# A first tile table over seven batches instead of six, in a layer that sorts tokens by expert pair

## The chip, the core and the metric

The kernel runs on one core of one Trainium2 chip. The metric is the device time of one execution in microseconds (us); three runs of the kernel before gave 473.03, 474.17 and 475.4. Five engines work from queues of their own and wait for each other by semaphores: TensorE (PE; its weight loads are listed as PEld), VectorE (DVE), ScalarE (ACT), GpSimd (POOL) and SyncE (SP, which here only issues DMAs).

## The reference, cut to what matters

```python
x = x + attn(layernorm(x))          # 8 batches x 1024 tokens x 128 features, fp32
x = x + moe(layernorm(x))
# attn: layernorm, spiral convolution along the 1024 tokens, + x; layernorm, silu MLP 128 -> 512 -> 128, + x
# moe, per token:
top, idx = top_k(x @ router_w.T, 2)             # 8 experts, two are chosen
p = softmax(top)
out = sum over both of p * (gelu(x @ w1[e].T + b1[e]) @ w2[e].T + b2[e])     # 128 -> 256 -> 128
```

## The kernel before, in words

**First part, a pipeline over batches.** `iteration(i)` exists once for each engine, for i = 0 to 7 (`LAST` is 7). In it TensorE runs the MLP of batch i in four quarters (`mlp_up(i, c)`, `mlp_down(i, c)`), and the other engines prepare later batches. Beside that stands the routing of earlier ones. For batch i-1: `x2_sum` and `x2_stats` (VectorE), `x2_scales` (GpSimd), `x2_norm` (ScalarE, eight activations into the tile `rows`), `xm_turn` (TensorE, eight transposes into `turn_p`), `xm_copy` (ScalarE) and `route` (TensorE, router logits into `route_p`). For batch i-2: `choose` (VectorE, 17 small instructions that pick two experts for each token), `probabilities` (ScalarE), `place` (TensorE, counts a position for each token), `positions` (VectorE) and `sort_rows` (GpSimd): eight indirect DMAs that scatter the batch's 1024 rows to `sorted_rows` in device memory, ordered by pair of experts. There are 28 pairs, each with a region of its own.

**The tile table.** A tile is 128 sorted rows of one pair, and there are 91 tiles. Which rows a tile has is written into `table` by a chain that goes back and forth between TensorE (`tile_counts`, `tile_sums`, `tile_facts`) and VectorE (`tile_numbers`, `tile_windows`, `tile_table`). The chain runs twice. Stage 0 counts the first `EARLY_BATCHES` batches and fills the first `EARLY` tiles, all of them full, so that they can start before the last batches are sorted; stage 1 fills the rest. Before the change `EARLY_BATCHES` is 6 and `EARLY` is 20, and stage 0 runs within `iteration(7)`, where TensorE waits for the finished table before it goes on to `xm_turn(6)`.

**Second part, the tile loop**, also written once for each engine, over steps s from -3 to 90. In step s TensorE does `tile_up(s+1)`, `tile_turn(s+3)` (a transpose into `xt_p`) and `tile_down(s)`; ScalarE does `gelu(s+1)`, `x_copy(s+3)` and `weights(s+3)` (copies the two experts' weights into a ring); VectorE does the two biases of tile s+1 and adds the two experts of tile s; GpSimd stores tile s by an indirect DMA. SP loads tile s (`tile(s)`) when result s-7 is there. It loads tile 0 only when the batches of stage 0 are scattered, and tile `EARLY` only when all are. The biases of a tile also wait until the store of four tiles before has landed (`out_id`, four buffers).

The class `Tail` says in which step each engine does what is left of the routing. Before the change that is: for batch 6 `choose`, `place`, `positions` and `sort_rows`; for batch 7 everything from `x2_norm` on; and stage 1 of the table.

Of the kernel before, what the change touches and what calls it, by code (L numbers as in the profile page):

```python
# [48 lines left out]

EARLY_BATCHES = 6  # L50
EARLY = (EARLY_BATCHES * LENGTH - NP * (TILE - 1)) // TILE
# [10 lines left out]
def block_moe_kernel(nc, x, cols, w1, w2, b2, router, mw1, mw2, out):  # L62
# [13 lines left out]
    with ctx, nc.allow_low_precision(reason="counts of at most 64 are whole in bf16"):  # L76
# [284 lines left out]
        def live_tile(s):  # L361
            return 0 <= s < TILES
# [7 lines left out]
        class Tail:  # L370


            norm = 0
            choose_sixth = 0
            place_sixth = 1
            tanh_sixth = 1
            positions_sixth = 2
            turn = 1
            evict = 2
            logits = 3  # L380
            choose = 3
            tanh = 4
            place = 5
            positions = 5
            counts = 5
            sums = 6
            facts = 7

        def both_experts(packed):
# [53 lines left out]
        def _(pool):  # L443
# [136 lines left out]
            x0_scales(2)  # L580
            for i in range(LAST + 1):
                iteration(i)

            def store(s):

                pool.wait_ge(s_o, s + 1)
                k = s % OUTS
                g.indirect_dma_start(out_rows, bass.IndirectOffsetOnAxis(out_id[k][:, :], 0), result[k][:, :], None,  # L588
                                     bounds_check=TOKENS - 1, oob_is_err=False).then_inc(s_put[k], 16)

            x2_scales(LAST)
            for s in range(TILES + 1):
                if live_tile(s - 1):
                    store(s - 1)
                if Tail.positions_sixth <= s < Tail.positions_sixth + 4:
                    k = 2 * (s - Tail.positions_sixth)
                    sort_rows(LAST - 1, range(k, k + 2))
                if Tail.positions < s <= Tail.positions + TPB:
                    k = s - Tail.positions - 1
                    sort_rows(LAST, range(k, k + 1))  # L600
# [3 lines left out]
        def _(a):  # L604
# [142 lines left out]
            a.wait_ge(s_b1, 1)  # L747
            for i in range(0, LAST + 1):
                iteration(i)
            load_table(ACT.Gelu, 1)  # L750

# [25 lines left out]

            packed_a = [[a.alloc_register(f"packed_a{q}{k}") for k in range(GROUP)] for q in range(2)]
            for s in range(-3, TILES):
                if live_tile(s + 1):  # L780
                    gelu(s + 1)
                if live_tile(s + 3):
                    x_copy(s + 3)
                    weights(s + 3)
                if s == Tail.norm:
                    x2_norm(LAST)
                if s == Tail.tanh_sixth:
                    probabilities(LAST - 1)
                if s == Tail.evict:
                    xm_copy(LAST)  # L790
                if s == Tail.tanh:
                    probabilities(LAST)
# [3 lines left out]
        def _(pe):  # L796
# [93 lines left out]
            def tile_counts(stage):  # L890
                b = EARLY_BATCHES if stage == 0 else BATCHES
                pe.wait_ge(s_chosen, b)
                if stage == 0:
                    pe.wait_ge(s_xmt, b - 1)
                else:
                    pe.wait_ge(s_xmt, BATCHES)
                t.matmul(count_p, before[b % 2][:, :], ones_b[:, 0:1], start=True, stop=True)\
                    .then_inc(s_tc, 1)
# [11 lines left out]
            def iteration(i):  # L910
# [16 lines left out]
                if live(chosen_b):  # L927
                    place(chosen_b)
                    if chosen_b == EARLY_BATCHES - 1:
                        tile_counts(0)  # L930
                if live(i):
                    mlp_down(i, 1)
                    if chosen_b == EARLY_BATCHES - 1:
                        tile_sums(0)
                if live(b0):
                    if chosen_b == EARLY_BATCHES - 1:
                        tile_facts(0)
                        pe.wait_ge(s_table, 1)
                    xm_turn(b0)
# [33 lines left out]
            pe.wait_ge(s_folded, 6)  # L973
            for i in range(0, LAST + 1):
                iteration(i)

            def tile_up(s):
# [42 lines left out]
            for s in range(-3, TILES):  # L1020
# [6 lines left out]
                if live_tile(s + 1):  # L1027
                    at[s + 1] = experts_of(s + 1)
                if s == Tail.place_sixth:
                    place(LAST - 1)  # L1030
                if s == Tail.turn:
                    xm_turn(LAST)
                if s == Tail.logits:
# [12 lines left out]
        def _(v):  # L1046
# [121 lines left out]

            def choose(b):

# [3 lines left out]
                chain(d.tensor_tensor(scored[:, :, :], scored[:, :, :], wide(order[:, :, :]), ALU.mult))  # L1174
                chain(d.tensor_reduce(pick1[:, :, :], scored[:, :, :], AX, ALU.max))
                chain(d.tensor_tensor(first[:, :, :], scored[:, :, :], wide(pick1[:, :, :]), ALU.is_equal))
                chain(d.scalar_tensor_tensor(out=masked[:, :, :], in0=first[:, :, :], scalar=-LARGE, in1=logit_p,
# [3 lines left out]
                chain(d.tensor_tensor(scored[:, :, :], scored[:, :, :], wide(order[:, :, :]), ALU.mult))  # L1181
                chain(d.tensor_reduce(pick2[:, :, :], scored[:, :, :], AX, ALU.max))
                d.tensor_tensor(best[:, :, :], best[:, :, :], runner[:, :, :], ALU.subtract)
                d.tensor_tensor(first_low[:, :, :], pick1[:, :, :], pick2[:, :, :], ALU.is_gt)
# [7 lines left out]
                if b == 0:  # L1192
                    d.tensor_copy(before[1][:, :], in_batch[:, :]).then_inc(s_chosen, 1)
                else:
                    if b == LAST:
                        v.wait_ge(s_tc, 1)
                    d.tensor_tensor(before[(b + 1) % 2][:, :], before[b % 2][:, :], in_batch[:, :], ALU.add)\
                        .then_inc(s_chosen, 1)

            def positions(b):  # L1200
# [73 lines left out]
            def iteration(i):  # L1274
# [20 lines left out]
                if live(b2):  # L1295
                    scans(b2, rotated)
                if chosen_b == EARLY_BATCHES - 1:
                    tile_numbers(0)
                    tile_windows(0)
                    tile_table(0)  # L1300
                if live(b1):
# [120 lines left out]
            pair_facts()  # L1422
            for i in range(1, LAST + 1):
                iteration(i)

            def experts_of(s):
# [44 lines left out]
            v.wait_ge(s_folded, 6)  # L1471
            x2_sum(LAST)
            x2_stats(LAST)
            for s in range(-1, TILES):
# [6 lines left out]
                if live_tile(s + 1):  # L1481
                    second_bias(s + 1)
                if s == Tail.choose_sixth:
                    choose(LAST - 1)
                if s == Tail.positions_sixth:
                    positions(LAST - 1)
                if s == Tail.choose:
                    choose(LAST)
                if s == Tail.positions:
# [40 lines left out]
```

## Time and profile before

| | before |
|---|---|
| median of 3 runs | 474.17 us (473.03 to 475.4) |
| the profiled execution | 473.91 us, of which the span on the core is 472.1 us |
| mean granted TensorE clock | 0.94 |
| PE, DVE, ACT, POOL busy | 81%, 76%, 68%, 57% of the span |
| the chain that ended last | PE 47%, DVE 26%, ACT 6%, issue 6%, POOL 3%, DMA 2% |

Busy shares are means over parts with different limits: in the tile loop's steady part TensorE is busy without a gap, while around the change of parts (about 240 to 330 us) every engine waits at times. So the timeline of that stretch is what has to be read.

### The profile page before, as it was taken

What the parts mean: (1) busy time and instruction counts of PE and PEld (TensorE: products, weight loads), DVE (VectorE), ACT (ScalarE), POOL (GpSimd) and SP (SyncE); (2) the same over time, 40 slices, a digit from 0 to 9 for tenths busy, and PEclk for the clock granted to TensorE, in tenths of its full rate; (3) what the DMA queues carried; (4) which work ended last, traced back from release to release, by engine and by line L of the source; (5) the groups of instructions that cost most, each with busy time, mean ns of one, the idle gap of its engine ahead of it and who ended that gap; (6) DMA issues with size and microseconds to landing.
All of it is one profiled execution on the core that took longest, in us unless ns stands there. A gap on an engine that the chain in (4) does not pass through costs nothing.

```text
span 472.1 us, 11387 instructions
## 1 busy us (share of the span) xinstructions
PE 382.5 (81%) x2812; PEld 341.4 (72%) x2812; DVE 357.4 (76%) x1329; ACT 321.9 (68%) x773; POOL 269.2 (57%) x331
## 2 busy tenths in 40 slices
PE   1274179979888889897978698949999999999990
PEld 1232168677767768686857597949999999999990
DVE  7999989988999999995451659645777777677770
ACT  4882387888878889767443844735777777777750
POOL 6970737454888887575552237773544555555441
PEclk9997569999999999999988889997999999999996
DMA  7649000000020202020214023433333333333200
GB/s 254 189 150 320 12 1 1 1 1 2 13 83 7 90 12 85 1 95 25 73 47 139 22 67 123 142 99 102 104 99 94 103 109 106 101 108 109 77 4 0
DMA packets 33283, 37.42 MB, mean 79 GB/s; under 512 B 5254, under 2 KB 29331, under 8 KB 33092
## 3 DMA queue, kind: packets, MB, share of 16 engines
q1 hardware_dynamic: 27236, 23.56, 17.2%
q0 software_dynamic: 5984, 13.13, 8.0%
q8 instruction: 26, 0.43, 0.4%
q14 instruction: 37, 0.30, 0.2%
HBM read 19.52 MB, written 18.92 MB: 81 GB/s over the span
## 4 chain that ended last, share of the span: by engine, by line
PE 47%; DVE 26%; ACT 6%; issue 6%; POOL 3%; DMA 2%; DVEq 0%; POOLq 0%; ACTq 0%; SPq 0%
PE up_p L985 15%; PE down_p L1002 7%; PE up_p L1002 7%; PE down_p L829 5%; DVE stats L1088 4%; PE turn_p L801 4%; ACT rows L658 3%; DVE work L1152 2%; ACT work L631 2%; DVE work L1150 2%; PE route_p L867 2%; PE down_p L994 2%; DVE mom L1094 2%; POOL scale L542 1%; DVE work L1118 1%
## 5 line engine op out<-in xcount | busy, mean ns | idle before, releaser
L588 POOL DMA_INDIRECT out<-result,out_id x91 | 89.7, 986 | 84.3 <-DVE result L1466 58.7
L985 PE MATMUL up_p<-xt,work 128*128 128x128 f32 x728 | 99.3, 281 | 1.0 <-ACT work L775 0.8
L560 POOL DMA_INDIRECT sorted_rows<-rows,pos x64 | 77.2, 1207 | 40.0 <-DVE pos L1207 22.6
L985 PEld LDWEIGHTS up_p<-xt,work 128*128 128x128 f32 x728 | 91.0, 196 | 1.8 <-issue 1.4
L760 ACT ACTIVATE hid_t<-up_p 128x512 f32<-128x512 f32 x91 | 54.3, 597 | 53.3 <-PE up_p L985 53.2
L775 ACT ACTIVATE work<-mw_c 128x256 f32 x182 | 65.7, 415 | 1.0 <-issue 0.8
L829 PEld LDWEIGHTS down_p<-w_sb,work 128*128 128x128 f32 x512 | 60.8, 193 | 5.1 <-issue 4.8
L829 PE MATMUL down_p<-w_sb,work 128*128 128x128 f32 x512 | 63.6, 278 | 0.0
L801 PE MATMUL turn_p<-ident,work 128*128 128x128 f32 x192 | 28.8, 299 | 29.9 <-ACT work L644 11.2
L618 ACT ACTIVATE work<-up_p,b_all 128x512 f32<-128x512 f32 x64 | 41.4, 681 | 16.7 <-PE up_p L815 16.6
L1002 PE MATMUL down_p<-mw_sb,hid_t 128*128 x368 | 50.1, 280 | 0.6 <-ACT hid_t L760 0.6
L801 PEld LDWEIGHTS turn_p<-ident,work 128*128 128x128 f32 x192 | 24.3, 155 | 35.7 <-ACT work L644 11.6
L1002 PE MATMUL up_p<-mw_sb,hid_t 128*128 x360 | 48.7, 279 | 0.4 <-DVE result L1466 0.4
L1002 PEld LDWEIGHTS down_p<-mw_sb,hid_t 128*128 128x128 f32 x368 | 46.3, 197 | 1.0 <-issue 1.0
L1002 PEld LDWEIGHTS up_p<-mw_sb,hid_t 128*128 128x128 f32 x360 | 44.5, 195 | 0.7 <-issue 0.6
L631 ACT ACTIVATE work<-work,shift,scale 128x128 f32<-128x128 f32 x64 | 25.5, 481 | 26.3 <-POOL shift L543 26.3
L755 ACT ACTIVATE xt<-down_p,one_col 128x128 f32<-128x128 f32 x91 | 33.0, 363 | 10.1 <-PE down_p L994 10.1
L1442 DVE SCALAR_TENSOR_TENSOR biased<-b_all,tin 128x128 f32<-128x128 f32 x91 | 32.1, 353 | 9.7 <-issue 9.7
L1449 DVE SCALAR_TENSOR_TENSOR biased<-b_all,tin,biased 128x128 f32<-128x128 f32 x91 | 32.0, 351 | 3.1 <-issue 1.1
L813 PE MATMUL up_p<-h_lo,w_hi 128*128 128x512 f32 x64 | 29.0, 453 | 3.8 <-DVE h_lo L1164 3.0
L1460 DVE SCALAR_TENSOR_TENSOR biased<-up_p,tin,biased 128x128 f32<-128x128 f32 x45 | 15.8, 350 | 20.6 <-PE up_p L1002 20.4
L994 PE MATMUL down_p<-ident,tin 128*128 128x128 f32 x91 | 25.5, 280 | 7.2 <-DMA tin<-sorted_rows 5.0
(237 smaller groups left out, 771.1 us busy)
## 6 DMA issues: line engine op xcount, KB each, us to landing
tin<-sorted_rows SPq DMA_DIRECT2D x91, 136.0 KB, 2.2
resid<-in_x SPq DMA_DIRECT2D x8, 512.0 KB, 3.8
sorted_rows<-zeros SPq DMA_DIRECT2D x29, 136.0 KB, 2.3
out<-result,out_id POOLq DMA_INDIRECT x91
work<-in_mw SPq DMA_DIRECT2D x1, 1024.0 KB, 6.3
sorted_rows<-rows,pos POOLq DMA_INDIRECT x64, 2.5
work<-in_w SPq DMA_DIRECT2D x1, 256.0 KB
w_sb<-in_w SPq DMA_DIRECT2D x1, 256.0 KB
```

Source lines behind the costliest of these rows:

```text
L560: g.indirect_dma_start(sorted_dram, bass.IndirectOffsetOnAxis(pos[b % 2][:, j:j + 1], 0), rows[b % ROWBUFS][:, j, :], None).then_inc(s_sor ...
L588: g.indirect_dma_start(out_rows, bass.IndirectOffsetOnAxis(out_id[k][:, :], 0), result[k][:, :], None, bounds_check=TOKENS - 1, oob_is_err ...
L618: s_.activation(half(silu[c % 2], h), up_p[k % 3][:, :], ACT.Silu, bias=b1_all[:, c:c + 1])\
L631: last = s_.activation(h2[:, j, :], x1[b % 2][:, j, :], ACT.Identity, bias=shift1[:, j:j + 1], scale=scale1[:, j:j + 1])
L755: s_.activation(xt[s % 2][:, :], xt_p, ACT.Identity, bias=one_col[:, :]).then_inc(s_xs, 1)
L760: s_.activation(hid_t[s % 2][:, :], mid_p[s % 2][:, :], ACT.Gelu).then_inc(s_gelu, 1)
L775: last = s_.activation(ring[s % RING][:, k * EF:(k + 1) * EF], mw1_c[:, bass.ds(at[k], EF)], ACT.Copy)
L801: last = t.transpose(turn_p[:, j * TILE:(j + 1) * TILE], src(j), ident[:, :])
L829: last = t.matmul(down_p[:, j * D:(j + 1) * D], silu[c % 2][:, j * TILE:(j + 1) * TILE], w2_sb[:, c, :], start=False, stop=c == FC - 1, sk ...
L985: last = t.matmul(mid_p[s % 2][:, c * TILE:(c + 1) * TILE], ring[s % RING][:, c * 128:(c + 1) * 128], xt[s % 2][:, :], start=True, stop=True)
L994: t.transpose(xt_p, tin[s % INS][:, 0:D], ident[:, :]).then_inc(s_xt, 1)
L1002: last = t.matmul(y_p[s % 2][:, e * D:(e + 1) * D], hid_t[s % 2][:, c * 128:(c + 1) * 128], mw2_sb[:, bass.ds(at, D)], start=c % EC == 0, ...
```

## The change

`EARLY_BATCHES` becomes 7, so that `EARLY` is (7 x 1024 - 28 x 127) // 128 = 28. Iteration 7 is written out for each engine. TensorE, VectorE and GpSimd choose, place and scatter batch 6 in it, and stage 0 of the table comes behind that. TensorE's `xm_turn(7)`, ScalarE's `x2_norm(7)` and `xm_copy(7)` and VectorE's `x2_sum(7)` and `x2_stats(7)` stand ahead of the tile loop. Of batch 7, `route` now stands in step -1, `choose` in three parts in steps 0 to 2, and its eight scatters behind the stores of tiles 6, 8, ... 20 (before: behind each store from tile 5 on).

```diff
-EARLY_BATCHES = 6
+EARLY_BATCHES = 7
...
         class Tail:
-            norm = 0
-            choose_sixth = 0
-            place_sixth = 1
-            tanh_sixth = 1
-            positions_sixth = 2
-            turn = 1
-            evict = 2
-            logits = 3
-            choose = 3
+            logits = -1
+            choose = 0
             tanh = 4
-            place = 5
+            place = 4
             positions = 5
             counts = 5
             sums = 6
             facts = 7
+            sort = 6
+            apart = 2
...
# GpSimd
-            for i in range(LAST + 1):
+            for i in range(LAST):
                 iteration(i)
+            x2_scales(LAST - 1)
+            sort_rows(LAST - 2, range(TPB))
+            sort_rows(LAST - 1, range(TPB))
+            x2_scales(LAST)
...
-            x2_scales(LAST)
-            for s in range(TILES + 1):
-                if live_tile(s - 1):
-                    store(s - 1)
-                if Tail.positions_sixth <= s < Tail.positions_sixth + 4:
-                    k = 2 * (s - Tail.positions_sixth)
-                    sort_rows(LAST - 1, range(k, k + 2))
-                if Tail.positions < s <= Tail.positions + TPB:
-                    k = s - Tail.positions - 1
+            for s in range(TILES):
+                store(s)
+                k, rest = divmod(s - Tail.sort, Tail.apart)
+                if 0 <= k < TPB and rest == 0:
                     sort_rows(LAST, range(k, k + 1))
...
# ScalarE
+            silu_act(LAST, 0)
+            silu_act(LAST, 1)
+            x2_norm(LAST - 1)
+            silu_act(LAST, 2)
+            xm_copy(LAST - 1)
+            silu_act(LAST, 3)
+            probabilities(LAST - 2)
+            a.wait_ge(s_prob, LAST - 1)
+            probabilities(LAST - 1)
             load_table(ACT.Gelu, 1)
...
+            for s in range(3):
+                weights(s)
+            x2_norm(LAST)
+            xm_copy(LAST)
             for s in range(-3, TILES):
...
# TensorE
+            mlp_up(LAST, 0)
+            mlp_up(LAST, 1)
+            mlp_down(LAST, 0)
+            mlp_up(LAST, 2)
+            place(LAST - 2)
+            xm_turn(LAST - 1)
+            mlp_down(LAST, 1)
+            mlp_up(LAST, 3)
+            route(LAST - 1)
+            mlp_down(LAST, 2)
+            mlp_down(LAST, 3)
+            place(LAST - 1)
+            tile_counts(0)
+            tile_sums(0)
+            tile_facts(0)
+            xm_turn(LAST)
...
# VectorE
+            x2_sum(LAST - 1)
+            x2_stats(LAST - 1)
+            choose(LAST - 2)
+            positions(LAST - 2)
+            choose(LAST - 1)
+            x2_sum(LAST)
+            positions(LAST - 1)
+            tile_numbers(0)
+            x2_stats(LAST)
+            tile_windows(0)
+            tile_table(0)
...
-                if s == Tail.choose:
-                    choose(LAST)
+                if Tail.choose <= s < Tail.choose + 3:
+                    choose(LAST, s - Tail.choose)
```

GpSimd's queue at the end of the first part, before (`rows2` holds batch 5, `rows0` batch 6, `rows1` batch 7; `mom2` and `scale2` belong to `x2_scales`, here of batch 7):

```order
L560 DMA sorted_rows<-rows2,pos1 233088x272 x8
L548 TENSOR_TENSOR tmp<-mom2,neg_one 128x8
L549 TENSOR_TENSOR tmp<-mom2,eps 128x8
L550 TENSOR_TENSOR scale2<-tmp,neg_half 128x8
L551 TENSOR_TENSOR shift2<-tmp,scale2 128x8
L588 DMA out<-result0,out_id0 8192x128
L588 DMA out<-result1,out_id1 8192x128
L560 DMA sorted_rows<-rows0,pos0 233088x272 x2
```

The same place of GpSimd's queue in the change:

```order
L556 DMA sorted_rows<-rows2,pos1 233088x272 x8
L556 DMA sorted_rows<-rows0,pos0 233088x272 x8
L544 TENSOR_TENSOR tmp<-mom2,neg_one 128x8
L545 TENSOR_TENSOR tmp<-mom2,eps 128x8
L546 TENSOR_TENSOR scale2<-tmp,neg_half 128x8
L547 TENSOR_TENSOR shift2<-tmp,scale2 128x8
L589 DMA out<-result0,out_id0 8192x128
```

All eight scatters of batch 6 have moved from between the stores to ahead of `x2_scales(7)`.

ScalarE's queue in iteration 7, before, from the first `silu` to the load of the gelu table (`th` and the two small writes to `rows` are `probabilities(5)`, the eight 128x128 ones `x2_norm(6)`, the 128x1024 one `xm_copy(6)`):

```order
L618 ACTIVATE work<-up_p,b_all 128x512 [waits down_done,up_done] x6
L670 ACTIVATE th<-gap 128x8 [waits gap_ready]
L672 ACTIVATE rows<-th,half_pow 128x8 [waits tanh_ready]
L673 ACTIVATE rows<-th,half_pow 128x8
L658 ACTIVATE rows<-rows,shift,scale 128x128 [waits x2_scales]
L658 ACTIVATE rows<-rows,shift,scale 128x128 x7
L665 ACTIVATE work<-turn_p 128x1024 [waits router_done,xm_turned]
L618 ACTIVATE work<-up_p,b_all 128x512 [waits down_done,up_done] x2
L610 ACT_TABLE_LOAD
```

The same place in the change, where the first `th` belongs to batch 5 and the second to batch 6:

```order
L614 ACTIVATE work<-up_p,b_all 128x512 [waits down_done,up_done] x4
L654 ACTIVATE rows<-rows,shift,scale 128x128 [waits x2_scales]
L654 ACTIVATE rows<-rows,shift,scale 128x128 x7
L614 ACTIVATE work<-up_p,b_all 128x512 [waits down_done,up_done] x2
L661 ACTIVATE work<-turn_p 128x1024 [waits router_done,xm_turned]
L614 ACTIVATE work<-up_p,b_all 128x512 [waits down_done,up_done] x2
L666 ACTIVATE th<-gap 128x8 [waits gap_ready]
L668 ACTIVATE rows<-th,half_pow 128x8 [waits tanh_ready]
L669 ACTIVATE rows<-th,half_pow 128x8
L666 ACTIVATE th<-gap 128x8 [waits gap_ready,probabilities_ready]
L668 ACTIVATE rows<-th,half_pow 128x8 [waits tanh_ready]
L669 ACTIVATE rows<-th,half_pow 128x8
```

`x2_norm(6)` has moved ahead of the third pair of `silu`, and `probabilities(5)` from behind the third pair to behind the fourth.

## Rows read from the trace of the kernel before

**Rows 1.** Timeline, TensorE, L1002: first matmul of tile_down 0, 5, 8, 21, 22.

```profile
263.77 1.84 PE L1002 MATMUL down_p<-mw_sb,hid_t 128*128 x8
...
283.83 0.61 PE L1002 MATMUL up_p<-mw_sb,hid_t 128*128 x4
...
294.34 1.06 PE L1002 MATMUL down_p<-mw_sb,hid_t 128*128 x8
...
328.59 1.06 PE L1002 MATMUL up_p<-mw_sb,hid_t 128*128 x8
...
330.49 0.72 PE L1002 MATMUL down_p<-mw_sb,hid_t 128*128 x5
```

**Rows 2.** Three stretches: length, busy time of each engine, PEclk, DMA share, GB/s.

```profile
251.00:252.00 1.00, 1.00 (x7) 0.90 (x6) 0.00 (x0) 0.41 (x1) 0.69 (x1) 0.62 0.42 135
...
280.00:300.00 20.00, 17.76 (x155) 16.79 (x156) 17.06 (x73) 10.88 (x31) 15.15 (x16) 1.00 0.42 133
...
330.00:360.00 30.00, 30.00 (x271) 30.00 (x271) 21.71 (x80) 23.10 (x64) 15.81 (x17) 1.00 0.36 100
```

**Rows 3.** Timeline, the wait at tile 20: batch 7's last scatter, tile 20's turn.

```profile
312.89 1.05 POOL L560 DMA_INDIRECT sorted_rows<-rows,pos  x1 [0.30 <-DVE result L1466]
...
318.33 0.47 PE L994 MATMUL down_p<-ident,tin 128*128 128x128 f32 x1 [5.04 <-DMA tin<-sorted_rows]
```

**Rows 4.** Timeline, GpSimd in iteration 7: x2_scales(6), first and last scatter of batch 5.

```profile
234.82 0.20 POOL L548 TENSOR_TENSOR tmp<-mom,neg_one 128x8 f32<-128x8 f32 x1 [4.52 <-DVE mom L1094]
...
237.00 0.20 POOL L551 TENSOR_TENSOR shift<-tmp,scale 128x8 f32<-128x8 f32 x1
241.76 1.06 POOL L560 DMA_INDIRECT sorted_rows<-rows,pos  x1 [4.55 <-DVE pos L1207]
...
250.73 0.96 POOL L560 DMA_INDIRECT sorted_rows<-rows,pos  x1 [0.30 <-issue]
```

**Rows 5.** Timeline, ScalarE: four silu, probabilities(5), x2_norm(6), xm_copy(6), x_copy(0).

```profile
231.85 2.75 ACT L618 ACTIVATE work<-up_p,b_all 128x512 f32<-128x512 f32 x4 [5.04 <-PE up_p L815]
...
240.25 0.20 ACT L670 ACTIVATE th<-gap 128x8 f32<-128x8 f32 x1
...
240.88 3.17 ACT L658 ACTIVATE rows<-rows,shift,scale 128x128 f32<-128x128 f32 x8
249.02 1.02 ACT L665 ACTIVATE work<-turn_p 128x1024 f32<-128x1024 f32 x1 [4.98 <-PE turn_p L801]
...
258.99 0.37 ACT L755 ACTIVATE xt<-down_p,one_col 128x128 f32<-128x128 f32 x1 [5.20 <-PE down_p L994]
```

**Rows 6.** Timeline, TensorE: a down quarter, up(7, 0), xm_turn(6), tile_up(1), route(7).

```profile
229.07 2.03 PE L829 MATMUL down_p<-w_sb,work 128*128 128x128 f32 x16
230.86 0.48 PE L813 MATMUL up_p<-h_lo,w_hi 128*128 128x512 f32 x1
...
247.02 1.97 PE L801 MATMUL turn_p<-ident,rows 128*128 128x128 f32 x8 [1.38 <-DVE mask L1270]
...
261.85 1.92 PE L985 MATMUL up_p<-xt,work 128*128 128x128 f32 x8
...
279.08 1.92 PE L867 MATMUL route_p<-router_sb,work 128*128 128x8 f32 x16 [0.47 <-DVE pos L1207]
```

**Rows 7.** Timeline, VectorE: positions(5), stage 0's last write, first and last of choose(7).

```profile
241.03 0.38 DVE L1207 TENSOR_REDUCE pos<-placed 128x8 uint32<-128x224 f32 x1
...
246.78 0.18 DVE L1270 TENSOR_SCALAR mask<-beyond 128x20 uint32<-128x20 f32 x1
...
281.04 0.23 DVE L1172 TENSOR_REDUCE best<-route_p 128x8 f32<-128x64 f32 x1 [0.62 <-PE route_p L867]
...
285.03 0.17 DVE L1197 TENSOR_TENSOR before<-before,in_batch 128x28 bf16<-128x28 bf16 x1
```

**Rows 8.** Timeline, iteration 5: a scan on VectorE and a scatter on GpSimd beside it.

```profile
196.98 2.34 DVE L1150 TENSOR_TENSOR_SCAN work<-mag,start_v,work 128x1024 f32<-128x1024 f32 x1
...
197.35 2.84 POOL L560 DMA_INDIRECT sorted_rows<-rows,pos  x1 [4.86 <-DVE pos L1207]
```

More of the change, by code:

```diff
@@ L747, in _ @@
             a.wait_ge(s_b1, 1)
-            for i in range(0, LAST + 1):
+            for i in range(0, LAST):
                 iteration(i)
+            silu_act(LAST, 0)
[7 more added lines that the diff above has]
+            probabilities(LAST - 1)
             load_table(ACT.Gelu, 1)
@@ L783, in _ @@
                     x_copy(s + 3)
[L784 to L790, printed above, removed]
+                    if s >= 0:
+                        weights(s + 3)
                 if s == Tail.tanh:
@@ L892, in tile_counts @@
                 pe.wait_ge(s_chosen, b)
[L893 to L896, printed above, removed]
+                pe.wait_ge(s_xmt, b)
                 t.matmul(count_p, before[b % 2][:, :], ones_b[:, 0:1], start=True, stop=True)\
@@ L928, in iteration @@
                     place(chosen_b)
-                    if chosen_b == EARLY_BATCHES - 1:
-                        tile_counts(0)
                 if live(i):
                     mlp_down(i, 1)
-                    if chosen_b == EARLY_BATCHES - 1:
-                        tile_sums(0)
                 if live(b0):
-                    if chosen_b == EARLY_BATCHES - 1:
-                        tile_facts(0)
-                        pe.wait_ge(s_table, 1)
                     xm_turn(b0)
@@ L973, in _ @@
             pe.wait_ge(s_folded, 6)
-            for i in range(0, LAST + 1):
+            for i in range(0, LAST):
                 iteration(i)
+            mlp_up(LAST, 0)
[14 more added lines that the diff above has]
+            xm_turn(LAST)
             def tile_up(s):
@@ L1028, in _ @@
                     at[s + 1] = experts_of(s + 1)
[L1029 to L1032, printed above, removed]
                 if s == Tail.logits:
@@ L1167, in wide, with choose_first @@
                 return ap.to_broadcast([128, TPB, n])
-            def choose(b):
+            def choose_first(b):
                 v.wait_ge(s_rt, b + 1)
@@ L1175, in choose, with choose_second @@
                 chain(d.tensor_reduce(pick1[:, :, :], scored[:, :, :], AX, ALU.max))
+            def choose_second(b):
                 chain(d.tensor_tensor(first[:, :, :], scored[:, :, :], wide(pick1[:, :, :]), ALU.is_equal))
@@ L1182, in choose, with choose_pair @@
                 chain(d.tensor_reduce(pick2[:, :, :], scored[:, :, :], AX, ALU.max))
+            def choose_pair(b):
                 d.tensor_tensor(best[:, :, :], best[:, :, :], runner[:, :, :], ALU.subtract)
@@ L1194, in choose @@
                 else:
-                    if b == LAST:
-                        v.wait_ge(s_tc, 1)
                     d.tensor_tensor(before[(b + 1) % 2][:, :], before[b % 2][:, :], in_batch[:, :], ALU.add)\
                         .then_inc(s_chosen, 1)
+            def choose(b, part=None):
+                for k, step in enumerate((choose_first, choose_second, choose_pair)):
+                    if part in (None, k):
+                        step(b)
             def positions(b):
@@ L1296, in iteration @@
                     scans(b2, rotated)
[L1297 to L1300, printed above, removed]
                 if live(b1):
@@ L1422, in _ @@
             pair_facts()
-            for i in range(1, LAST + 1):
+            for i in range(1, LAST):
                 iteration(i)
+            x2_sum(LAST - 1)
[9 more added lines that the diff above has]
+            tile_table(0)
             def experts_of(s):
@@ L1471, in _ @@
             v.wait_ge(s_folded, 6)
-            x2_sum(LAST)
-            x2_stats(LAST)
             for s in range(-1, TILES):
@@ L1482, in _ @@
                     second_bias(s + 1)
[L1483 to L1486, printed above, removed]
-                if s == Tail.choose:
-                    choose(LAST)
+                if Tail.choose <= s < Tail.choose + 3:
+                    choose(LAST, s - Tail.choose)
                 if s == Tail.positions:
```

## The prediction, written before the changed kernel ran

> **What bounds the kernel now.** I read the chain that ended last, the timeline of 186 to 335 us engine by engine, and the stretches. In the tile loop's steady part TensorE is the bound: it is busy for all of 330 to 360 us, and one tile takes 330.49 - 328.59 = 1.90 us [rows 1, 2]. Up to tile 21 it is not: `tile_down` of tile 0 starts at 263.77, of tile 8 at 294.34, of tile 21 at 328.59. At 1.90 each these stretches of 8 and 13 tiles would take 15.2 and 24.7 us; they take 30.6 and 34.2. So **15.4 us** are lost to tile 8 (batches 6 and 7 are being routed between the tiles) and **9.5 us** from tile 8 to tile 21 (stores wait behind scatters, and tile 20 waits for batch 7) [rows 1]. In the second loss one wait is plain: batch 7's last scatter starts at 312.89 and tile 20 is turned at 318.33, 5.44 us later, with TensorE idle for 5.04 us of it [rows 3]. After tile 21 nothing in the change acts, so its price is how much later or earlier tile 28 comes, and three terms make that: when tile 0 starts, what is lost to tile 8, what is lost from 8 to 28.
>
> **Term 1, the start of the tile loop.** I follow the changed queues on the clock of the run before, which is the same up to 237 us. Three things gate tile 0: its rows must be scattered (batch 6 now too), `table` must be there, and ScalarE and TensorE must be through `x2_norm(7)`, `xm_turn(7)` and `xm_copy(7)`, which stand ahead of the loop. The last is the latest, because `x2_scales(7)` stands behind sixteen scatters on GpSimd.
>
> When can the first of these go? `sort_rows(5)` waits for `probabilities(5)`, which moves behind `silu` of the last quarter. `x2_scales(6)` ends at 237.00 + 0.20 = 237.2 [rows 4]. `x2_norm(6)` now follows it at once and takes 3.17: 240.4 [rows 5]. `xm_turn(6)` then follows `place(5)`: at the upper clock level I take half of the 1.97 us of the row, 1.0: 241.4. The down quarter takes 230.86 - 229.07 = 1.8: 243.2 [rows 6]. From the start of an up quarter to its first `silu` it is 231.85 - 230.86 = 1.0, and two `silu` are half of 2.75: 245.6 [rows 5, 6]. `probabilities(5)` takes less than 240.88 - 240.25 + 0.2, say 0.7: 246.3 [rows 5]. With the 0.3 us that the hand-over took before (positions end at 241.41, the scatter starts at 241.76) the first scatter starts at **246.6**, 4.8 us later than the 241.76 of before [rows 4, 7].
>
> Eight scatters start (250.73 - 241.76) / 7 = 1.28 apart [rows 4]. Fifteen such steps put the sixteenth at 265.8, its end at 266.8. `x2_scales` takes from 234.82 to 237.20, 2.4 us: 269.4 with the hand-over [rows 4]. `x2_norm(7)` 3.2: 272.6. `xm_turn(7)`, on a TensorE that has rested since about 259, at the lower level as at 247.02, 1.97: 274.6. `xm_copy(7)` 1.0 and `x_copy(0)` 0.4: 276.0 [rows 5, 6]. Then `tile_up(0)` at the lower level 1.9, `route(7)` 1.9 at the upper level and some 3.5 at the lower, `tile_up(1)` 1.0 [rows 6]. Before, the level rose within 251 to 252 us (granted clock 0.62, both levels mixed), 4.4 us after work resumed at 247.02 [rows 2, 6]. With the gap for `xm_copy` I let it rise in the middle of `route(7)`, at 2.3: `tile_down(0)` starts at about **281.1**. If it rises at once 280.0, if later 282.3. That is **17.3 us later** than 263.77 (16.2 to 18.5), but with `route(7)` done.
>
> What this cover hides: batch 6's rows land 5.44 after 265.8, at 271.2, 3 us before `xm_turn(7)` ends. Its positions need `route(6)` (245 to 247), `choose(6)` (281.04 to 285.20 for batch 7, so 4.2) and `place`, `x2_sum(7)`: about 253, where its first scatter's turn is 246.6 + 8 x 1.28 = 256.8 [rows 3, 4, 7]. The table took 5.5 us from the end of positions to its last write (241.41 to 246.96); with `x2_stats(7)` between its parts some 8, so 261, 8 us before ScalarE and TensorE go on [rows 7]. The wait of TensorE for the table before `xm_turn(6)`, 2 us before 247.02, goes too, and buys nothing, since GpSimd's queue is later.
>
> **Term 2, to tile 8.** `place`, counts, sums and facts stay, each with its answer from VectorE. Before, steps 5 to 8 took 294.34 - 283.83 = 10.5 where 5.7 would do, so they cost **4.8** [rows 1]. `choose(7)`'s 4.2 us now fall into three steps. VectorE is busy 21.71 of 30 us in the steady part, 1.37 in a step, so a step has 0.53 free: 2.6 are left over [rows 2, 7]. TensorE's second layer of tile s waits for result s-2 only, so a lag of some 1.7 us is free, and I take **0.7**. In all 5.5 instead of 15.4: **-9.9**. Bounds: 4.0 if all is covered, 8.1 if none of the 2.6 is. What goes are the stalls of before in steps 1 to 4: eight `x2_norm` on ScalarE and `choose(6)` on VectorE between tiles, `place(6)`, `xm_turn(7)` and `route(7)`.
>
> **Term 3, from tile 8 to tile 28.** A scatter and two stores cost GpSimd 3 x 1.28 = 3.84 and TensorE needs 3.80 for two tiles: the queue no longer falls behind by much, and the four result buffers cover that [rows 1, 4]. The gate moves from tile 20 to tile 28. I count from `tile_down(0)`. Tile 8 goes down at 15.2 + 5.5 = 20.7, its result and the start of its store come some 3 us later, 23.8. From there GpSimd has 12 stores and 7 scatters up to the start of the last one, 19 x 1.28 = 24.3: 48.1. Tile 28 can be turned 5.44 later, at 53.6 [rows 3]. It is wanted just before `tile_down(25)`, 20.7 + 17 x 1.90 - 0.1 = 52.9. So TensorE waits **0.8**. Bounds: 0; and 3.2, if each of the 19 takes 1.05 + 0.30 + 0.06 as the dearer rows do [rows 3, 4]. Instead of 9.5: **-8.7**.
>
> **The sum:** 17.3 - 9.9 - 8.7 = **-1.3 us**. Against the profiled execution, 473.91, that is 472.6; it stands 0.26 below the median of the three runs, so on the median I say **472.9**. A measurement of this kernel tells about 0.5% (2.4 us) from no change: this is no change, with two large terms that nearly cancel.
>
> **A rule weighed.** A scatter beside a scan on VectorE that reads two tiles of SBUF took 2.84 us, where those of rows 4 took 0.96 [rows 4, 8]. The Trainium skill, SBUF — State Buffer, section "SBUF: two separate sides", says that GpSimd and VectorE share a pair of ports under an exclusive lock, held for a whole instruction, and that VectorE takes it against a GpSimd instruction that reads SBUF also with two SBUF inputs. By that rule `choose(6)` and the table's chain, with many such small instructions, would hold up the sixteen scatters, and the sum would come out higher. The eight of rows 4 kept their 1.28 while stage 0's chain ran on VectorE (241 to 247), so the sum goes by that, and the other is a rival.
>
> **The rivals.**
> - *Faster, 33%: the ends of the bounds that are kind.* TensorE is at the upper level by `route(7)` (-1.1), VectorE's lag costs nothing (-0.7), tile 28 has its rows in time (-0.8): -3.9, **470.3**. For it: in 280 to 300 waits of 1 to 2 us left the clock at 1.00 [rows 2]. Against: all three must come.
> - *Slower, 13%: the gate at tile 28 shuts.* With 1.41 us for each of GpSimd's 19 instructions the wait is 3.2 (+2.4); a rest of that length may cost the upper level again, as behind tile 20, about 2.4 more: +3.5, **477.7**. It decides from a last scatter that starts 2 us later than 48.1 after `tile_down(0)`. Against: most scatters and stores took 0.96 to 0.99 with 0.30 between.
> - *Slower, 9%: scatters held up by VectorE.* Two of the sixteen like that of rows 8 are 2 x 1.88 = 3.8 us on the path that starts tile 0: +2.5, **476.7**. Against: no scan or long two-input instruction runs on VectorE from 246 to 267.
> - *As worked out, 45%:* within 0.5%, 471.8 to 476.5; its own range is 470.8 to 475.3.
>
> Faster by over 0.5% 33%, within 45%, slower 22%. The range takes in the kind end and both slow rivals: **468.0 to 478.0**.
>
> **What would show it.** Right: the first scatter of batch 5 at 246 to 247, sixteen in a row, `x2_scales(7)` at about 267, `tile_down(0)` at 280 to 282, no step between 1 and 4 over 3 us, a wait of at most 1 to 2 us before tile 28's turn. Wrong: tile 0 waiting for its load and not for ScalarE; scatters over 1.5 us; steps at the lower level after step 1; a wait at tile 28 over 2.5 us; or `tile_down(0)` before 277, which would mean that GpSimd's queue doesn't gate it.

## The result, and the profile after

The changed kernel takes **477.25 us** in the median of 10 runs (476.07 to 478.12), the kernel before 473.8 (472.86 to 475.4, 10 runs): ratio **1.0068**, 95% interval 1.005 to 1.0086. It is slower by 2.4 to 4.1 us. The forecast was 472.9 and no change; the time is inside the range that was given, the direction is not.

| | before | after |
|---|---|---|
| profiled execution, us | 473.91 | 476.13 |
| its span, us | 472.1 | 474.4 |
| mean granted clock | 0.940 | 0.927 |

The queues first: GpSimd's timeline of the changed kernel around the sixteen scatters (start, length, operation).

```profile
246.76 1.06 POOL L556 DMA_INDIRECT sorted_rows<-rows,pos  x1 [9.69 <-issue]
...
265.83 0.96 POOL L556 DMA_INDIRECT sorted_rows<-rows,pos  x1 [0.30 <-issue]
266.82 0.21 POOL L544 TENSOR_TENSOR tmp<-mom,neg_one 128x8 f32<-128x8 f32 x1
...
269.01 0.20 POOL L547 TENSOR_TENSOR shift<-tmp,scale 128x8 f32<-128x8 f32 x1
```

The marks of the forecast were 246.6, 265.8, 267 and 269.4: all within 0.2 us. Now TensorE's timeline of the same kernel, from the rest ahead of the loop to `tile_down` of tile 1, then `tile_down` of tiles 4 to 8, and tile 28's last scatter (GpSimd) and turn (`tile_down` is L1014, the turn of a tile L1006).

```profile
257.79 0.60 PE L910 MATMUL turn_p<-inside,valid_b 28*128 28x28 f32 x2
272.48 1.97 PE L806 MATMUL turn_p<-ident,rows 128*128 128x128 f32 x8 [14.09 <-ACT rows L654]
274.24 0.42 PE L1006 MATMUL down_p<-ident,tin 128*128 128x128 f32 x1
275.91 0.45 PE L1006 MATMUL down_p<-ident,tin 128*128 128x128 f32 x1 [1.25 <-ACT xt L761]
276.15 1.93 PE L997 MATMUL up_p<-xt,work 128*128 128x128 f32 x8
277.88 0.42 PE L1006 MATMUL down_p<-ident,tin 128*128 128x128 f32 x1
278.09 3.42 PE L872 MATMUL route_p<-router_sb,work 128*128 128x8 f32 x16
281.36 2.06 PE L997 MATMUL up_p<-xt,work 128*128 128x128 f32 x8
283.21 0.42 PE L1006 MATMUL down_p<-ident,tin 128*128 128x128 f32 x1
283.42 1.92 PE L1014 MATMUL down_p<-mw_sb,hid_t 128*128 x8
285.13 1.44 PE L997 MATMUL up_p<-xt,work 128*128 128x128 f32 x8
286.52 1.06 PE L1014 MATMUL up_p<-mw_sb,hid_t 128*128 x8
...
292.20 1.24 PE L1014 MATMUL down_p<-mw_sb,hid_t 128*128 x8
...
295.93 1.06 PE L1014 MATMUL up_p<-mw_sb,hid_t 128*128 x8
...
298.13 1.06 PE L1014 MATMUL down_p<-mw_sb,hid_t 128*128 x8
...
301.48 1.06 PE L1014 MATMUL up_p<-mw_sb,hid_t 128*128 x8
...
305.00 1.06 PE L1014 MATMUL down_p<-mw_sb,hid_t 128*128 x8
...
332.76 0.96 POOL L556 DMA_INDIRECT sorted_rows<-rows,pos  x1 [0.31 <-issue]
...
338.11 0.33 PE L1006 MATMUL down_p<-ident,tin 128*128 128x128 f32 x1 [0.81 <-DMA tin<-sorted_rows]
338.39 1.15 PE L1014 MATMUL up_p<-mw_sb,hid_t 128*128 x8
```

`xm_turn(7)` starts at 272.48 (forecast 272.6) and from 275.91 on TensorE works without a gap. But `route(7)`, `tile_up(1)` and `tile_down(0)` take 3.42, 2.06 and 1.92 us, which are lengths of the lower level of TensorE's clock (granted clock 0.50, 1.2 GHz; the upper one is 1.00, 2.4 GHz). The stretches of the same kernel say when it ended (columns as in [rows 2]):

```profile
276.00:285.00 9.00, 9.00 (x43) 9.00 (x44) 0.00 (x0) 2.69 (x7) 0.00 (x0) 0.50 0.01 2
285.00:286.00 1.00, 1.00 (x7) 1.00 (x7) 0.62 (x3) 0.00 (x0) 0.00 (x0) 0.53 0.00 0
286.00:287.00 1.00, 1.00 (x11) 1.00 (x11) 0.94 (x5) 0.39 (x1) 0.00 (x0) 1.00 0.00 0
```

A mean of 0.53 from 285 to 286 is 0.94 us at 0.50 and the rest at 1.00, so the level rose at 285.94: **10.0 us after unbroken work began**, where the 0.62 of [rows 2] puts it at 251.76 in the kernel before, 4.7 us after 247.02.

To compare executions, the table below counts from the start of one row, the down quarter of 2.03 us that starts at 229.07 in [rows 6] (228.95 here), since what lies ahead of it varies by some 2 us from one execution to the next. Each column is a difference of two starts in a kernel's timeline; "from 0" is the start of `tile_down` of tile 0, and 0 to 8 and 8 to 28 are the steps between the tiles' `tile_down`. There are two traces of the kernel before and three of the changed one.

| kernel | from 0 | 0 to 8 | 8 to 28 | quarter to end of span | level rose, after unbroken work began |
|---|---|---|---|---|---|
| before | 34.70, 34.43 | 30.57, 30.57 | 47.52, 47.49 | 243.0, 242.7 | |
| changed | 54.47, 54.48, 54.47 | 21.58, 21.54, 21.53 | 39.18, 39.35, 39.22 | 245.5, 245.6, 245.4 | 10.0, 9.8, 9.6 |

So the three terms are **+19.9, -9.0 and -8.3**, in sum **+2.6 us**, against a forecast of +17.3, -9.9 and -8.7. That lies inside the interval of the times.

### The profile page after: what moved, and what is told of

It is laid out like the page before. It is cut to its first block, busy times and chain, and to the rows that moved or that the text cites. A ratio compares the mean times of both kernels' runs of the same rounds, so it can differ in the third digit from the quotient of the medians.

```text
span 474.4 us, 11385 instructions
## 1 busy us (share of the span) xinstructions
PE 378.4 (80%) x2812; PEld 339.0 (71%) x2812; DVE 357.6 (75%) x1329; ACT 322.0 (68%) x773; POOL 268.5 (57%) x331
## 4 chain that ended last, share of the span: by engine, by line
PE 44%; DVE 24%; issue 7%; ACT 7%; POOL 6%; DMA 1%; DVEq 0%; POOLq 0%; SPq 0%
PE up_p L997 15%; PE up_p L1014 7%; PE down_p L1014 7%; DVE stats L1096 4%; PE down_p L834 3%; PE turn_p L806 3%; POOL sorted_rows L556 3%; ACT rows L654 3%; DVE work L1160 2%; ACT work L627 2%; DVE work L1158 2%; PE route_p L872 2%; PE down_p L1006 2%; DVE mom L1102 2%; POOL scale L538 1%
## 5 line engine op out<-in xcount | busy, mean ns | idle before, releaser
L1014 PE MATMUL down_p<-mw_sb,hid_t 128*128 x368 | 49.7, 279 | 0.0
L1014 PE MATMUL up_p<-mw_sb,hid_t 128*128 x360 | 47.6, 275 | 0.0
L1014 PEld LDWEIGHTS down_p<-mw_sb,hid_t 128*128 128x128 f32 x368 | 45.6, 195 | 0.2 <-issue 0.2
L1014 PEld LDWEIGHTS up_p<-mw_sb,hid_t 128*128 128x128 f32 x360 | 43.7, 192 | 0.1
L1486 DVE SCALAR_TENSOR_TENSOR biased<-down_p,tin,biased 128x128 f32<-128x128 f32 x46 | 16.1, 351 | 24.6 <-PE down_p L1014 22.1
L654 ACT ACTIVATE rows<-rows,shift,scale 128x128 f32<-128x128 f32 x64 | 25.4, 479 | 9.5 <-POOL shift L547 9.5
```

Source lines behind the costliest of these rows:

```text
L654: last = s_.activation(xm_of(b)[:, j, :], x2_of(b)[:, j, :], ACT.Identity, bias=shift2[:, j:j + 1], scale=scale2[:, j:j + 1])
L1014: last = t.matmul(y_p[s % 2][:, e * D:(e + 1) * D], hid_t[s % 2][:, c * 128:(c + 1) * 128], mw2_sb[:, bass.ds(at, D)], start=c % EC == 0, ...
```

## The experiments

Two theories stood against each other. **The clock:** the forecast's queues hold, and what it missed is that the lower level lasted through `route(7)`, whose 16 matmuls of 8 columns stand in the fill, the stretch from `xm_turn(7)` to `tile_down(0)`. **The queues:** the pace of the start is GpSimd's and ScalarE's alone, and the clock costs nothing that they don't hide. The runs are compared with the kernel before on the same chip; no edit changes what is computed, and the extra matmuls of two of them write a bank that is overwritten before it is read.

**1. The changed kernel again**, twice, and the kernel before a second time.

> The changed kernel once more, unaltered, for a second trace and more times. Theory of the clock (TensorE's upper level comes back only at about 285.6 us, 13.1 us after it went on working at 272.48): again 0.5 to 1.0% above the kernel before, 475.5 to 478; queue marks as in the first trace to within 0.3 us (first scatter of batch 5 at 246.8, the sixteenth at 265.8, the last turn before the loop at 272.5). If the time of the other trace is over 1 us longer, this theory wants that microsecond as more time at granted clock 0.50, with the scatters where they were. Rival (the result hangs on the GpSimd queue): a longer time then shows as later scatters.

> The changed kernel a third time, one look. Queue marks, relative to its own down quarter near 229, as in the first two traces to within 0.3 us; the level back 9 to 11 us after TensorE's unbroken work begins; at tile 28 a step of 3.0 to 3.3 us, or, if the last scatter lands late as in the run with fifty fillers (4.77 us instead of 2.42), one of over 5 us with a stretch at the lower level.

> The kernel before once more, one look, for the part of the difference that the first two traces don't show: 2.3 us of span against 3.3 to 3.5 between the medians. If the rest comes ahead of the change, the down quarters that started at 229.07 and 230.86 start within 1 us of that here, and later in the changed kernel (229.43 in its second trace). If it is chance, the two kernels' marks at that place spread alike, over some 2 us.

The changed kernel was timed at 477.89 us, ratio 1.0083 (1.0059 to 1.0106). Both further traces repeat the first one's row of the table to 0.2 us, and its late level to 0.4. Of the 3.45 us between the medians the traces show 2.6. The other 0.85 doesn't show ahead of the quarter, which starts at 229.07 and 229.98 in the kernel before and at 228.95, 229.43 and 228.89 in the changed one, alike within their spread. But the three traced executions of the changed kernel (476.13, 476.76 and 476.07) all lie below its median. Of its 18 executions with a clock on record, seven took 476.07 to 476.76 at a mean granted clock of 0.926 to 0.930; eleven took 477.14 to 478.91, nine of them at 0.923 or 0.924. So the longer executions have more time at the lower level, which no trace shows; where they have it is open.

**2. The narrow matmuls out of the fill.**

```diff
-            logits = -1
+            logits = 0
```

> The logits of batch 7 (the matmuls of 8 columns) stand behind the second layer of the first tile instead of ahead of it, so that none of them lies between the loop's first first layer and its first second layer. Theory of the clock, in the form that these narrow matmuls keep the upper level from coming back: the level rises some 3 us or more earlier than 285.6, the first second layer starts at 279 to 280 (283.42 less 3.42, or less still), the logits then take 1.9 at the upper level, and the kernel is 2 to 4 us faster (473 to 475). Form that the rise comes so many microseconds after the turn whatever stands there: rise still at 285 to 286, a gain of 0 to 1. Rival (no matter of the clock, only of order): the 3.4 us move behind the first second layer, gain or loss below 1.

474.76 us, ratio **1.0005** (0.999 to 1.0019): the loss is gone. TensorE's timeline of this kernel, and its stretches:

```profile
278.17 0.45 PE L1006 MATMUL down_p<-ident,tin 128*128 128x128 f32 x1 [1.25 <-ACT xt L761]
278.41 1.93 PE L997 MATMUL up_p<-xt,work 128*128 128x128 f32 x8
...
280.34 1.59 PE L997 MATMUL up_p<-xt,work 128*128 128x128 f32 x8
...
281.88 1.06 PE L1014 MATMUL down_p<-mw_sb,hid_t 128*128 x8
282.78 1.85 PE L872 MATMUL route_p<-router_sb,work 128*128 128x8 f32 x16
```

```profile
278.00:281.00 3.00, 2.83 (x14) 2.86 (x15) 0.00 (x0) 1.02 (x4) 0.00 (x0) 0.50 0.00 0
281.00:282.00 1.00, 1.00 (x9) 1.00 (x9) 0.00 (x0) 0.26 (x2) 0.00 (x0) 0.77 0.00 0
```

The level rose at 281.46, 3.3 us after unbroken work began. `tile_down(0)` starts 3.8 us earlier, and `route(7)`, behind it at the upper level, takes 1.85 and not 3.42. Its 1.8 us return in the first step (3.69); from the quarter to the end it is 242.4, 3.05 less than in the changed kernel. A clock that only counts from the restart would have risen at 288, as long after it as in the changed kernel; that form falls, and so does the theory of the queues alone, by which the move gives or takes less than 1 us. Nor is it the length of the rest: TensorE waits as long ahead of `xm_turn(7)` in this kernel (14.12 us) as in the changed one (14.09).

**3. TensorE kept busy through its rest.**

```diff
             tile_facts(0)
+            for _ in range(50):
+                t.matmul(up_p[0][:, :], w1_hi[:, 0:128], half(h_hi, 0), start=True, stop=True)
             xm_turn(LAST)
```

> Fifty matmuls of 512 columns, whose result is overwritten later, stand on TensorE between the facts of the first tile and the last turn before the loop, so that TensorE doesn't rest from 258 to 272 us. Theory of the clock: granted clock 1.00 from before the turn on; the first second layer starts at about 279 instead of 283.42, the first step takes 1.9 instead of 3.10, and the kernel is 4 to 6 us faster than the changed one (471 to 473). Rival (the order of the queues alone, the clock costs nothing on the path, because ScalarE's copies and GpSimd set the pace of the fill): within 1 us of the changed kernel. Second rival: the extra matmuls outlast the rest and push the turn back: turn at 274 or later, and a gain below 3 us.

A miss: 476.86 us, ratio 1.0052 (1.0023 to 1.0082), runs from 473.66 to 480.28. The stretches of this kernel, its two waits ahead of the loop, and its rows at tile 28 (from the chain that ended last, and from TensorE's timeline):

```profile
258.00:272.00 14.00, 14.00 (x54) 11.09 (x54) 1.15 (x8) 4.22 (x12) 9.38 (x12) 0.87 0.31 105
272.00:275.00 3.00, 1.23 (x10) 0.96 (x9) 0.67 (x3) 1.82 (x4) 0.00 (x0) 1.00 0.81 229
275.00:276.00 1.00, 0.46 (x2) 0.49 (x3) 0.00 (x0) 0.39 (x2) 0.00 (x0) 0.65 0.30 106
276.00:285.00 9.00, 9.00 (x44) 9.00 (x44) 0.00 (x0) 2.69 (x7) 0.00 (x0) 0.50 0.00 0
...
340.00:341.00 1.00, 1.00 (x5) 0.85 (x6) 0.00 (x0) 0.55 (x2) 0.00 (x0) 0.58 0.87 253
341.00:343.00 2.00, 2.00 (x11) 2.00 (x11) 0.71 (x3) 0.54 (x2) 0.00 (x0) 0.50 0.30 83
```

```profile
272.98 1.09 PE L806 MATMUL turn_p<-ident,rows 128*128 128x128 f32 x8 [0.96 <-ACT rows L654]
...
275.54 0.45 PE L1008 MATMUL down_p<-ident,tin 128*128 128x128 f32 x1 [1.35 <-ACT xt L761]
...
332.36 4.77 DMA sorted_rows<-rows,pos
...
339.89 0.33 PE L1008 MATMUL down_p<-ident,tin 128*128 128x128 f32 x1 [2.99 <-DMA tin<-sorted_rows]
```

The level held through the turn (1.09 us for it, so 0.9 gained) and fell at 275.3, within the second of two waits of 0.96 and 1.35 us: the rest was covered, the fill was not, and `route(7)` then ran at the lower level again (3.42). Tile 28 cost 3.7 us more here: the last scatter's rows landed 4.77 us after its start and not 2.42, TensorE waited 2.99, and the level fell once more, from 340.2 to 343.6. That is the price of the forecast's slower rival in another kernel, but not its reason: the last scatter starts as in the changed kernel (49.3 us after `tile_down(0)` in both), and its rows land late. Why they do is open. The traced execution, 479.61, is the third slowest of twelve, and one trace doesn't say how often this happens.

**4. What gates the start.** Two edits, on ScalarE and on GpSimd:

```diff
             silu_act(LAST, 2)
+            probabilities(LAST - 2)
             xm_copy(LAST - 1)
             silu_act(LAST, 3)
-            probabilities(LAST - 2)
```

> ScalarE's routing probabilities of batch 5 stand one place earlier, behind the third silu of the last quarter instead of behind the last. My reading that GpSimd's sixteen scatters gate the start of the loop: the first scatter of batch 5 at 242 to 243 instead of 246.76, the last scaling at about 263, the last turn at about 268.7, the first second layer 3.5 to 4 us earlier (279.5 to 280), the kernel 3 to 4.5 us faster than the changed one (473 to 474). Rival (the gate is the load of the first tile's rows or the table, not the queue): under 1 us of gain. With the theory of the clock the rise also comes some 4 us earlier, still 12 to 13 us after the turn.

```diff
             sort_rows(LAST - 2, range(TPB))
-            sort_rows(LAST - 1, range(TPB))
             x2_scales(LAST)
+            sort_rows(LAST - 1, range(TPB))
```

> Only the scaling of batch 7 on GpSimd moves, from behind the sixteen scatters to between batch 5's eight and batch 6's eight. Which of two gates opens last before the loop? My reading of the changed kernel: the turn of batch 7 (272.48) and the load of the first tile (last scatter 265.83 + 5.4 = 271.2) are only some 1 to 2 us apart in their effect, so that taking the first away shows the second: batch 6's last scatter 2.4 us later at about 268.5, the first tile turned at about 274, the turn of batch 7 near 263, the first second layer 0 to 1.5 us earlier than 283.42, the time within 1.5 us of the changed kernel. Rival (the turn of batch 7 alone is the gate, the load lands long before): the first tile's turn at 266 to 268 and a gain of 6 us.

The first gave 473.66 us, ratio 0.9989 (0.997 to 1.0007), with the first scatter and `tile_down(0)` both 3.9 us earlier from the quarter: the sixteen scatters do gate the start. The second gave 476.77, 1.0046 (1.0024 to 1.0068), with `tile_down(0)` 0.95 earlier: the turn of batch 7 went ahead by 7 us (267.25 in that trace), the last scatter went back to 270.44, and tile 0 was turned at 275.79, 5.35 behind it:

```profile
270.44 0.96 POOL L556 DMA_INDIRECT sorted_rows<-rows,pos  x1 [0.30 <-issue]
...
275.79 0.45 PE L1006 MATMUL down_p<-ident,tin 128*128 128x128 f32 x1 [6.57 <-issue]
```

That is the distance of tile 28's turn from its last scatter, so I take the load for the gate here, though the row names no releaser. Counted from the quarter this gate opens at 45.0, where in the changed kernel the turn of batch 7 opened its own at 45.3: what the edit takes from the turn it gives to the last scatter, 2.8 us later. In both, the level rose 10.7 to 10.9 us after unbroken work began.

**5. The scatters behind every store.**

```diff
-            apart = 2
+            apart = 1
```

> The last batch's scatters stand behind every store again, from tile 6 to 13. Third term of the forecast: tile 28 then finds its rows (the wait of 0.8 to 1.0 us and the slow step of 3.0 to 3.2 us there are gone, -1.2), but GpSimd needs 2.56 us for a store with its scatter where TensorE needs 1.90 a tile, so from tile 9 or so the four result buffers run out and steps of over 1.9 us appear between tile 10 and tile 16: 0 to 3 us. Sum: 1 us faster to 2 us slower than the changed kernel (476.5 to 479.5). Rival (the buffers cover the whole lag): 1.2 us faster and all steps from 9 on at 1.90.

476.11 us, ratio 1.0045 (1.0031 to 1.006). From tile 8 to 28 it takes 37.92, which is 20 steps of 1.90: no wait at tile 28, and no step in which a lag of the stores shows. The rival is right, the four result buffers cover all of it, and scattering only behind every second store costs 1.3 us here and buys nothing.

**6. Versions from these readings.** The first has the move of the probabilities, `route(7)` in TensorE's rest behind `xm_turn(7)`, and `x2_scales(7)` behind the fourth of batch 6's scatters. The second adds `choose(7)` ahead of VectorE's loop, and placing, facts and scatters four tiles earlier.

```diff
-            sort_rows(LAST - 1, range(TPB))
+            sort_rows(LAST - 1, range(4))
             x2_scales(LAST)
+            sort_rows(LAST - 1, range(4, TPB))
...
             xm_turn(LAST)
+            route(LAST)
...
-                if s == Tail.logits:
-                    route(LAST)
```

and for the second, beside them:

```diff
-            place = 4
-            positions = 5
+            place = 0
+            positions = 1
...
-            sort = 6
+            sort = 2
...
+            choose(LAST)
             at = {}
...
-                if Tail.choose <= s < Tail.choose + 3:
-                    choose(LAST, s - Tail.choose)
```

> Three moves together: the probabilities of batch 5 one place earlier on ScalarE, the scaling of batch 7 on GpSimd behind the fourth of batch 6's scatters, and the logits of batch 7 on TensorE right behind the turn of batch 7, ahead of the loop, in the time in which TensorE rested. By the two readings (GpSimd's queue gates the start; the narrow matmuls in the fill keep the lower level): batch 6's last scatter starts at about 264.6, the first tile is turned at about 270, the level rises 3 to 4 us after the loop's first first layer, the first second layer starts at 275 to 276.5 instead of 283.42, the rest as in the changed kernel: 468.5 to 471, so 3 to 5 us faster than the kernel before. Rival (the clock comes back only 13 us after TensorE went on, whatever it did): the level rises at 277 or earlier too, since the turn is earlier, but then the lower level covers less; the two differ in what the first step shows. Rival (something else gates, the table or the silu of the last quarter): a gain under 4 us against the changed kernel.

> As the kernel with three moves, and further: batch 7 is chosen on VectorE ahead of the loop, and its placing, positions, counts, sums and facts stand in steps 0 to 3 instead of 4 to 7, its scatters from tile 2 on. Second term of the forecast: the losses of steps 4 to 8 of the changed kernel (3.73, 2.20, 3.35, 3.52 where 1.90 would do, 5.2 in all) are answers from VectorE that come late because of what stands ahead of them there; with the choosing out of the loop I expect 1 to 3 us less of them, and no wait at tile 28, whose rows are then in place some 7 us earlier (-1.2). 465 to 469. Rival (the losses are the chains themselves, whatever stands ahead): the same 5.2 in steps 1 to 4, only the 1.2 gained; if ScalarE and VectorE are not yet in step so early in the loop, more than 5.2.

470.08 us, ratio 0.9913 (0.9895 to 0.9932), and **467.79**, 0.9867 (0.9846 to 0.9888). From the quarter, `tile_down(0)` starts at 48.1 and 47.5 (changed kernel 54.5); the level rose 5.9 and 2.9 us after unbroken work began. In both, tile 0 is turned right behind `route(7)`, which takes 3.58 at the lower level. The second takes 19.8 to tile 8 and 37.9 from there, 1.7 and 1.3 less than the first.

The third puts `x2_scales(7)` behind the second scatter and ScalarE's `x2_norm(7)` and `xm_copy(7)` ahead of the first weight copies; the fourth adds 31 matmuls (`keep`) in TensorE's waits:

```diff
-            sort_rows(LAST - 1, range(4))
+            sort_rows(LAST - 1, range(2))
             x2_scales(LAST)
...
+            x2_norm(LAST)
+            xm_copy(LAST)
             for s in range(3):
                 weights(s)
-            x2_norm(LAST)
-            xm_copy(LAST)
...
             tile_facts(0)
+            keep(11)
             xm_turn(LAST)
+            keep(4)
             route(LAST)
+            keep(14)
...
                     tile_turn(s + 3)
+                if s == -3:
+                    keep(2)
```

> As the kernel that also has batch 7's choosing ahead of the loop, with two more moves: the scaling of batch 7 behind the second of batch 6's scatters instead of the fourth, and ScalarE's norm and copy of batch 7 ahead of its first three weight copies, which wait for the table. By the reading that in that kernel the logits of batch 7 on TensorE (269.04 to 272.5) end 2 us after the first tile's rows are there (264.88 + 5.4 = 270.3): the turn of batch 7 at about 262, the logits over by 268.5, the first tile turned at 270 to 270.5, the loop 1.5 to 2.2 us earlier, 465.5 to 466.5. Rival (the load lands at 272 or so in any case): no gain, 467.5 to 468.

> As the kernel of this call without fillers, with 31 matmuls of 512 columns, whose results are overwritten later, in TensorE's waits ahead of the loop: 11 ahead of the turn of batch 7, 4 behind it, 14 behind the logits and 2 behind the first tile's turn. In the run with fifty of them the level held up to the turn and fell in the waits of 0.96 and 1.35 us behind them, with hardly any work between; here the waits are filled. Theory of the clock: granted clock 1.00 from 250 us on, the logits 1.85 instead of 3.5, the first layers 1.06 each, the first second layer 1.5 to 2.5 us earlier: 463.5 to 465. Rival (the level falls in the fill all the same, or the fillers outlast the wait for the load): the same time as without them or 1 us later, with rows at the lower level in the first three tiles.

465.93 us, ratio 0.9814 (0.9789 to 0.9839), and **464.81**, 0.9804 (0.9781 to 0.9828). Against the third, the fourth's `tile_down(0)` comes 1.4 us earlier from the quarter (44.6 against 46.1); their intervals overlap. Its TensorE timeline shows the fill at the upper level:

```profile
265.08 1.95 PE L873 MATMUL route_p<-router_sb,work 128*128 128x8 f32 x16 [0.19 <-ACT work L662]
266.89 3.47 PE L989 MATMUL up_p<-h_hi,w_hi 128*128 128x512 f32 x14
270.57 0.30 PE L1015 MATMUL down_p<-ident,tin 128*128 128x128 f32 x1 [0.21 <-issue]
270.63 0.71 PE L989 MATMUL up_p<-h_hi,w_hi 128*128 128x512 f32 x2
271.42 0.30 PE L1015 MATMUL down_p<-ident,tin 128*128 128x128 f32 x1
271.56 1.12 PE L1006 MATMUL up_p<-xt,work 128*128 128x128 f32 x8
```

Most of the first eleven, 258.86 to 263, ran at 0.50 (the level had fallen before 257, against what was expected), it rose at 262 and held from there.

## Why the prediction was wrong

**The step that failed is in Term 1:** "With the gap for `xm_copy` I let it rise in the middle of `route(7)`, at 2.3". Up to the start of `xm_turn(7)` the term is right to 0.1 us. From there to `tile_down(0)` it has 8.5 us and 10.9 were measured: `route(7)` wholly at the lower level (3.42) and `tile_up(1)` too (2.06 where 1.0 stood). The bounds, 280.0 to 282.3, were too narrow as well: the later one (276.0 + 1.9 + 3.5 + 1.0) has the level back by the end of `route(7)`, and it came back 4.6 us after `tile_up(1)` behind that had begun. The 4.4 us that the term goes by (4.7 by its own 0.62) were read behind another kind of work. In the kernel before there stood, behind the turn at 247.02, six matmuls of 512 columns and the first 0.4 us of a down quarter; here, 3.4 us of 8-column matmuls.

```profile
248.64 0.78 PE L813 MATMUL up_p<-h_lo,w_hi 128*128 128x512 f32 x1
...
251.35 2.15 PE L829 MATMUL down_p<-w_sb,work 128*128 128x128 f32 x16
```

Term 1 came to +19.9 and not +17.3.

**Term 2** has three errors, of about +1.2, +0.4 and -0.7. The first step ran at the lower level (3.10, 3.02 and 2.88 in three traces), 1.0 to 1.2 that the term doesn't have; this is the same failed step once more. The placing and its answers cost 5.2 in steps 4 to 8 (3.73 + 2.20 + 3.35 + 3.52 less four times 1.90), where 4.8 stood. VectorE's lag, set at 0.7, is nothing: steps 1 to 4 are at 1.89 to 1.90. Sum 6.4, not 5.5.

**Term 3** was right in mechanism and size: the gate moved to tile 28, the last scatter starts 49.3 us after `tile_down(0)` (48.1 worked out; 0.9 of the 1.2 is tile 8's later start), tile 28 is turned 5.35 later, TensorE waits 0.81, and the two steps there lose 1.25 (0.8 forecast).

The errors, +2.6, +0.9 and +0.4, turn -1.3 into the +2.6 of the traces. That the time lies inside the range is luck: the range reached 478.0 for two slow rivals, and neither is what happened. Of the rivals, the one with scatters held up falls: of the sixteen none took over 1.06 us, so the port lock of the Trainium skill (SBUF — State Buffer, "SBUF: two separate sides") showed no price beside these VectorE instructions. The gate at tile 28 did not shut in the changed kernel's three traces (0.8 to 1.0 us of wait). Of the faster rival's three kind ends one came, VectorE's lag.

Four readings of the prediction are off without much weight in the sum: tile 28's wait is 0.7 by its own numbers (53.6 less 52.9), its 19 GpSimd instructions are 13 stores and 6 scatters, TensorE's wait for the table ahead of 247.02 is 1.38 us in [rows 6] and not 2, and the longest wait in 280 to 300 is 1.30 us, not 1 to 2.

Experiment 2 shows the cause of the loss: with that one piece of work elsewhere the kernel is within 0.2% of the one before, which was the forecast.

## What to carry to other kernels

When a change gives TensorE a long rest ahead of a stretch that sets the end, work out the restart by what stands in it, and take the narrow matmuls out of the fill: in the third version of experiment 6 they end 2.02 us before the first tile can be turned, and cost nothing there. A queue of one engine can be followed on paper to 0.2 us over 25 us; the clock could not, so its bounds should be those of the whole fill at either level. Look, too, for the gate behind the gate before moving one: a turn 7 us earlier bought 0.95.

## What the runs showed of the hardware

- Counted from the end of the last wait ahead of it, the upper level came back 9.4 to 10.9 us after unbroken work began in the seven traces with `route(7)` in the fill, and 2.9 to 5.9 us in the four with it elsewhere and no extra matmuls (3.3, 5.9, 2.9, 4.6). In the seven it was 4.0 to 5.5 us after the first matmul behind `route(7)` had started.
- The level fell within the second of two waits of 0.96 and 1.35 us with 1.2 us of work between them (experiment 3), while a wait of 1.30 us at 288.5 in the kernel before, in a busier stretch, left it at 1.00 [rows 2].
- The last scatter's rows landed 4.77 us after its start in experiment 3, where 2.42 to 2.43 was seen in four other traces; the cause is open.
